# Hyperbolic edge pass: the chain of small operations once for two groups, with a ring of six gather slots

## What was changed

The coefficients are worked out for two groups (a pair, 16 tiles) in one chain, on 128 x 16 values. The gathered rows get six slots in place of four; the two more, and the one-hots that belong to them, lie in room that another layer's tile leaves unused here. On VectorE a pair's sixteen dot products and the next pair's two one-hot operations stand ahead of the pair's chain, and the chain's gaps hold the adds of the pair before. On TensorE a pair's sixteen look-ups come first, then the sixteen sums of the pair before, with the next pair's transposes between them. The stages of ScalarE and TensorE, loops before, are written out.

```diff
-                rows = mb("rows", [128, U, G, XG])
-                onehot_b, onehot = mb("onehot_b", [128, 2, G, P], BF16), mb("onehot", [128, U, G, P])
-                X, V = mb("X", [128, 2, G]), mb("V", [128, 2, G])
-                cols = mb("cols", [128, 2, 13, G])
+                room = S.xT.rearrange("p k n -> p (k n)")
+                rows, onehot = mb("rows", [128, 4, G, XG]), mb("onehot", [128, 4, G, P])
+                last_rows = room[:, 0:PT * XG].rearrange("p (u t c) -> p u t c", u=2, t=G)
+                last_onehot = room[:, PT * XG:PT * (XG + P)].rearrange("p (u t e) -> p u t e", u=2, t=G)
+                X, V = mb("X", [128, 2, 2, G]), mb("V", [128, 2, 2, G])
+                cols = mb("cols", [128, 2, 13, 2, G])
...
                 @block.gpsimd
                 def _(pool):
-                    gather_groups(pool, ends, S.rows, rows, summed, gathered, go)
+                    for n in range(GROUPS):
+                        if n >= RING:
+                            pool.wait_ge(summed, (n - RING + 1) * G)
+                            pool.sem_inc(go, 1)
+                        for t in range(G):
+                            pool.indirect_dma_start(
+                                out=rows_of_pair(n // 2)[:, n % 2, t, :], out_offset=None, in_=S.rows,
+                                in_offset=bass.IndirectOffsetOnAxis(ap=ends[:, n * G + t:n * G + t + 1], axis=0))\
+                                .then_inc(gathered[n % RING], 16)
...
-                        gaps = iter(add[:4] + dots[:LB] + add[4:] + dots[LB:])
+                        gaps = iter([lambda k=k: add_up(k) for k in range((p - 1) * PT, p * PT)] if p else [])
...
-                    pipeline(dve, (0, lambda q: one_hots(dve, S, q, onehot_b, local, selected)),
-                             (0, first_dots), (1, coefs), written_out=True)
+                    select(0)
+                    select(1)
+                    for p in range(PAIRS):
+                        columns(p)
+                        for k in range(p * PT, (p + 1) * PT):
+                            dot(k)
+                        if p + 1 < PAIRS:
+                            select(2 * p + 2)
+                            select(2 * p + 3)
+                        coefs(p)
+                    for k in range((PAIRS - 1) * PT, PAIRS * PT):
+                        add_up(k)
...
-                    pipeline(act, (0, lambda q: widen(act, S, q, 4, onehot_b, onehot, onehot_t, turned, turned_out, 1)),
-                             (1, answer))
+                    widen_one_hots(0)
+                    widen_one_hots(1)
+                    for p in range(PAIRS):
+                        if p:
+                            scale(p - 1)
+                        if p + 1 < PAIRS:
+                            widen_one_hots(2 * p + 2)
+                        answer(p)
+                        if p + 1 < PAIRS:
+                            widen_one_hots(2 * p + 3)
+                    scale(PAIRS - 1)
...
-                    pipeline(pe, (0, lambda q: turn(pe, S, q, 4, onehot_b, selected, turned, turned_out, 1)),
-                             (2, total(range(4))), (0, look_up(range(LB))),
-                             (2, total(range(4, G))), (0, look_up(range(LB, G))))
+                    turn_one_hots(0)
+                    turn_one_hots(1)
+                    for p in range(PAIRS + 1):
+                        if p < PAIRS:
+                            for k in range(p * PT, (p + 1) * PT):
+                                look_up(k)
+                        for k in range((p - 1) * PT, p * PT) if p else ():
+                            if k % PT == 2 and p + 1 < PAIRS:
+                                turn_one_hots(2 * p + 2)
+                            if k % PT == G and p + 1 < PAIRS:
+                                turn_one_hots(2 * p + 3)
+                            total(k)
+                        if p == 0:
+                            turn_one_hots(2)
+                            turn_one_hots(3)
```

More of the change, by code:

```diff
@@ L2216, in _ @@
                     ch.link(dve.tensor_copy(S.x2[:], nodes[:, :, D]))
-            gathered = [sem(f"gathered{u}") for u in range(U)]
+            RING = 6
+            PAIRS = GROUPS // 2
+            PT = 2 * G
+            LB = 3
+            gathered = [sem(f"gathered{u}") for u in range(RING)]
             (go, selected, turned, turned_out, looked_up, dotted, ready, scaled, summed, added,
@@ L2226, in mb, with rows_of_pair, onehot_of, dots_done @@
                     return ctx2.enter_context(nc.sbuf_tensor(f"hyp_{what}", shape, dt))
-                rows = mb("rows", [128, U, G, XG])
-                onehot_b, onehot = mb("onehot_b", [128, 2, G, P], BF16), mb("onehot", [128, U, G, P])
-                onehot_t = mb("onehot_t", [P, 2, G, 128])
-                X, V = mb("X", [128, 2, G]), mb("V", [128, 2, G])
-                Y, wts = mb("Y", [128, 2, G]), mb("wts", [128, 2, G])
-                cols = mb("cols", [128, 2, 13, G])
-                LB = 3
+                room = S.xT.rearrange("p k n -> p (k n)")
+                rows, onehot = mb("rows", [128, 4, G, XG]), mb("onehot", [128, 4, G, P])
+                last_rows = room[:, 0:PT * XG].rearrange("p (u t c) -> p u t c", u=2, t=G)
+                last_onehot = room[:, PT * XG:PT * (XG + P)].rearrange("p (u t e) -> p u t e", u=2, t=G)
+                onehot_b, onehot_t = mb("onehot_b", [128, 2, G, P], BF16), mb("onehot_t", [P, 2, G, 128])
+                X, V = mb("X", [128, 2, 2, G]), mb("V", [128, 2, 2, G])
+                Y, wts = mb("Y", [128, 2, 2, G]), mb("wts", [128, 2, 2, G])
+                cols = mb("cols", [128, 2, 13, 2, G])
+                def rows_of_pair(p):
+                    return last_rows if p % 3 == 2 else rows[:, 2 * (p % 3):2 * (p % 3) + 2]
+                def onehot_of(n):
+                    return last_onehot[:, n % 2] if n % RING >= 4 else onehot[:, n % RING]
+                def dots_done(k):
+                    return 2 * (k // PT + 1) + 2 * (k + 1)
                 @block.gpsimd
                 def _(pool):
-                    gather_groups(pool, ends, S.rows, rows, summed, gathered, go)
+                    for n in range(GROUPS):
[7 more added lines that the diff above has]
+                                .then_inc(gathered[n % RING], 16)
                 @block.vector
@@ L2243, in _ @@
                     ids = BlockIds(nc, dve, blk)
[L2245 to L2270, removed]
-                        gaps = iter(add[:4] + dots[:LB] + add[4:] + dots[LB:])
+                    def select(n):
+                        dve.tensor_tensor(onehot_b[:, n % 2], bc_mid(S.iota[:, 0:P], G),
+                                          bc(local[:, n * G:(n + 1) * G], P), ALU.is_equal).then_inc(selected, 1)
@@ new lines, in columns, with dot @@
+                    def columns(p):
+                        h = p % 2
+                        for n in (2 * p, 2 * p + 1):
+                            dve.wait_ge(gathered[n % RING], (n // RING + 1) * 16 * G)
+                        dve.tensor_copy(wts[:, h], S.edge_w[:, p * PT:(p + 1) * PT].rearrange("p (u t) -> p u t", t=G))\
+                           .then_inc(dotted, 1)
+                        dve.tensor_copy(Y[:, h], rows_of_pair(p)[:, :, :, D]).then_inc(dotted, 1)
+                    def dot(k):
+                        p, u, t = k // PT, k // G % 2, k % G
+                        h = p % 2
+                        dve.wait_ge(looked_up, k + 1)
+                        src = S.ps[:, 5 + k % LB, 0:D + 1]
+                        dve.tensor_copy(X[:, h, u, t:t + 1], src[:, D:D + 1]).then_inc(dotted, 1)
+                        if k >= 2:
+                            dve.wait_ge(dotted, dots_done(k - 2))
+                        dve.tensor_tensor_reduce(junk[:, k % 2, :], src[:, 0:D], rows_of_pair(p)[:, u, t, 0:D],
+                                                 1.0, 0.0, ALU.mult, ALU.add, V[:, h, u, t:t + 1]).then_inc(dotted, 1)
@@ L2273, in fill, with add_up, coefs @@
+                    def add_up(k):
+                        n = k // G
+                        accumulate(dve, S, Group(n, n % U, n // U, n), ids, D + 1, 4, summed, added, [k % G])
+                    def coefs(p):
+                        h = p % 2
+                        gaps = iter([lambda k=k: add_up(k) for k in range((p - 1) * PT, p * PT)] if p else [])
                         def fill():
@@ L2280, in fill_some @@
                                 fill()
-                        c = Chain(dve, coef_step, q.n * COEF)
+                        c = Chain(dve, coef_step, p * COEF)
                         c.meanwhile = fill_some
@@ L2286, in ask @@
                         def ask(work, gap):
-                            if isinstance(q.n, int) and q.n < 2:
-                                jobs.append(work)
+                            jobs.append(work)
                             asked[0] += 1
@@ L2292, in ask @@
```

(55 more changed lines are left out.)

## The program it belongs to

```python
def mobius_add(x, y, c):
    x2, y2 = (_sqnorm(x), _sqnorm(y))
    xy = jnp.sum(x * y, axis=-1, keepdims=True)
    num = (1.0 + 2.0 * c * xy + c * y2) * x + (1.0 - c * x2) * y
    den = 1.0 + 2.0 * c * xy + c * c * x2 * y2
    return num / jnp.maximum(den, MIN_NORM)

def logmap(p, base, c):
    sub = mobius_add(-base, p, c)
    sn = _norm(sub)
    sc = jnp.sqrt(c)
    return 2.0 / (sc * _lam(base, c)) * _artanh(sc * sn) * sub / sn
...
x_src = x[src]
x_dst = x[dst]
msg = logmap(x_src, x_dst, c)
msg = msg * edge_weight[:, None]
agg = jax.ops.segment_sum(msg, dst, num_segments=N)
```

## Where the time went without the edit

| | us |
|---|---|
| time, median of 3 runs (lowest, highest) | 7944.35 (7939.0, 7951.66) |
| the profiled execution: its own time | 7936.81 |
| the profiled execution: span of the trace | 7935.0 |
| the edge pass, from the first gather's start (4460.7) to the last matmul of the sums (starts 5325.5) | 865 |
| GpSimd's wait for TensorE's sums in the steady part, 4520 to 5320 | 284.3 |
| VectorE's wait for TensorE's sums there | 94.8 |

### Profiler output for the unedited kernel

How to read it: one execution, slowest core, us unless ns; L and a number is a source line. 1 busy time by engine, 2 the same in 40 slices (tenths; PEclk the granted TensorE clock), 3 DMA queues, 4 the chain that set the end, 5 groups by cost and what they waited for, 6 DMA issues and landing times. The chain is left out here.

```text
span 7935.0 us, 82677 instructions
## 1 busy us (share of the span) xinstructions
PE 5008.7 (63%) x21442; PEld 3449.5 (43%) x21443; DVE 3977.9 (50%) x11544; ACT 2329.1 (29%) x4547; POOL 3368.1 (42%) x3181
## 2 busy tenths in 40 slices
PE   1215957777773786666687376755996555555585
PEld 0103635555552454444455254543664223332375
DVE  8200026666668344667553477775444334433544
ACT  0002325444442111222221255544332222121122
POOL 4772014555553432667302445530002764676143
PEclk9999978888886788788895577776998777776687
DMA  2102432222322434455403222220002332333423
GB/s 42 31 21 79 137 109 79 85 86 85 87 86 59 132 95 71 150 157 159 111 9 99 74 68 69 68 47 14 13 12 58 91 89 60 94 92 89 109 76 103
DMA packets 377709, 633.66 MB, mean 80 GB/s; under 512 B 130352, under 2 KB 258451, under 8 KB 376033
## 3 DMA queue, kind: packets, MB, share of 16 engines
q0 software_dynamic: 146096, 360.51, 16.1%
q1 hardware_dynamic: 231005, 263.55, 12.7%
q10 hardware_dynamic: 308, 6.40, 0.3%
HBM read 474.19 MB, written 155.98 MB: 79 GB/s over the span
## 5 line engine op out<-in xcount | busy, mean ns | idle before, releaser
L784 POOL DMA_INDIRECT conv_rows<-rows_b,index x832 | 855.4, 1028 | 1234.8 <-SPq L2708 882.5
L816 DVE TENSOR_TENSOR acc<-acc,ps 125x257 f32 (+1 forms) x1664 | 701.0, 421 | 965.2 <-DMA acc<-slots,ffn_slot_of 371.9
L2754 PE MATMUL ps<-conv_rows,conv_weight_of 128*125 128x256 f32 x1664 | 633.4, 519 | 609.9 <-issue 316.3
L784 POOL DMA_INDIRECT gat_rows<-rows,index x416 | 469.2, 1128 | 997.8 <-POOLq L93 467.3
L2754 PEld LDWEIGHTS ps<-conv_rows,conv_weight_of 128*125 128x125 f32 x1664 | 363.8, 246 | 879.4 <-issue 571.1
L532 PE MATMUL ps<-front_L_gnn_W_t,front_attr_t 64*125 64x256 f32 x800 | 377.0, 649 | 413.2 <-issue 383.9
L784 POOL DMA_INDIRECT mpnn_rows<-rows_b,index x416 | 480.2, 1154 | 354.1 <-POOLq L1650 153.8
L333 POOL DMA_INDIRECT records_src<-by_src_edge_stage,by_src_edge_slot x400 | 424.3, 1061 | 446.6 <-DMA by_src_edge_stage<-edge_rows 181.5
L784 POOL DMA_INDIRECT hyp_rows<-rows,index x416 | 421.7, 1014 | 417.8 <-PE ps L2361 284.3
L1024 ACT CAST room<-ps 125x1024 bf16<-125x1024 f32 x416 | 409.6, 1013 | 594.4 <-remote 400.7
L2742 ACT ACTIVATE conv_weight_of<-conv_onehot_b,index 128x125 f32<-128x125 bf16 x832 | 251.5, 386 | 989.3 <-DVE conv_onehot_b L2726 557.1
(11 more groups left out here) (591 smaller groups left out, 10634.8 us busy)
## 6 DMA issues: line engine op xcount, KB each, us to landing
mpnn_edge<-records_src SPq DMA_DIRECT2D x104, 512.0 KB
edge_rows<-front_edge_ring SPq DMA_DIRECT2D x100, 451.5 KB
by_src_edge_stage<-edge_rows SPq DMA_DIRECT2D x100, 451.5 KB
conv_rows<-rows_b,index POOLq DMA_INDIRECT x832
front_attr<-in_edge_attr SPq DMA_DIRECT2D x100, 112.0 KB
rows_b<-acc SPq DMA_DIRECT2D x15, 560.0 KB
second_w<-in_L_ffn_w SPq DMA_DIRECT2D x1, 8192.0 KB
slots<-mlp_y SPq DMA_DIRECT2D x56, 128.0 KB
```

The costliest lines, as they stand in the source:

```text
L784: pool.indirect_dma_start(out=rows[:, n % U, t, :], out_offset=None, in_=table, in_offset=bass.IndirectOffsetOnAxis(ap=ends[:, n * G + t:n ...
L816: dve.tensor_tensor(here, here, S.ps[0:P, t % banks, 0:width], ALU.add).then_inc(added, 1)
L2754: pe.matmul(S.ps[0:P, t, 0:D], weight_of[:, q.slot, t, :], rows[:, q.slot, t, :], start=True, stop=True).then_inc(summed, 1)
```

## Expected

The loop between VectorE and TensorE was taken to bound the edge pass. A pair at about 25 us saves 7 us, over 26 pairs about 180; less start 8 and end 5, net about 165: 7780 us, range 7705 to 7850.

## On the chip

Change in run time: +1.9%.

The changed kernel takes 8102.38 us (median of 8 runs, 8070.47 to 8119.83), the kernel before 7944.64 us (8 runs beside it): the ratio is 1.0189, 95% interval 1.0168 to 1.0209. It is slower by about 158 us. The profiled execution has a span of 8096.5 us. In it the edge pass lasts from 4480.1 us (first gather) to 5486.2 us (last matmul of the sums begins), 1006 us in place of 865.

What follows compares the result with a forecast made beforehand.

Steps and rivals of the forecast that it cites:

- The chain of small operations once per pair instead of once per group: Edge pass, VectorE: 26 of 52 chains go; one chain with eleven adds takes 9 to 11 us a pair.
- A pair takes 25 us: Edge pass: all of a pair's work sums to about 25 us, 7 us less than now, over 26 pairs about 180 us.
- Sixteen dot products in 8 to 10 us: Edge pass, VectorE: a pair's dots, 6.6 us at VectorE's 0.41 us each, take 8 to 10 us because of the look-up matmuls.
- The other terms of the sum: A pair's two one-hots 2.3 us, chain with eleven adds 9 to 11, five adds 2, waits for TensorE's turning 1 to 2.
- Gathers do not bind, as GpSimd mostly waits and six slots leave it a pair ahead: Edge pass, GpSimd: works 390 us of 800, mostly waits for totals, so gathers set no limit; no cost priced.
- The way to the other side: Edge pass: VectorE and TensorE wait in turn, TensorE's clock halves, a pair takes 33 us, about 7985 us; slower given 0.06.
- The start costs 8 us: Start of edge pass: sixteen tiles, not eight, are gathered before the first chain, costing about 8 us.

## Review

### Why the prediction was wrong

The main cause of the loss: TensorE now sums a pair (two groups, 16 tiles) in a row, so two ring slots come free one close behind the other and GpSimd issues sixteen gathers without a pause, where a group's sums freed one slot before and gave it at most eight in the steady part. From about the eighth gather of a run on, the results of TensorE's look-ups (the matmuls that fetch a tile's target rows) reach VectorE's dot products late: three or four times a pair VectorE waits 2.3 to 5.2 us, 11.4 us of a pair's 37.9. Shown by a pause after every fourth gather alone, which turned the changed kernel's ratio to the kernel before from 1.0189 (1.0168 to 1.0209) into 0.9879 (0.9858 to 0.9900), a pair's time from 37.9 to 28.3 us, and 69 waits over 2 us between the dot products of pairs 2 to 23 into none.

- **The chain of small operations once per pair instead of once per group.** Right: on 128 x 16 values it took 11.0 to 11.4 us, at the upper end of the 9 to 11 us forecast, and 26 of 52 chains went. What it replaced was read from one group, 11 us and 3.5 us behind it; over the steady groups it was 11.9 us and 4.1 us, which makes the 16 us of a group.
- **A pair takes 25 us.** Right only where no gathers run beside the look-ups: the second pair, whose look-ups ran beside none, took 25.1 us. The steady pairs took 37.9 us, two groups before 32.1 us.
- **Sixteen dot products in 8 to 10 us.** This is the term that missed: 21.1 us, and the waits of 11.4 us in it are the excess. The other terms of the sum (one-hots, chain, adds, TensorE's transposes; 14 to 17 us together) measured 16.8 us.
- **Gathers do not bind, as GpSimd mostly waits and six slots leave it a pair ahead.** The step that failed. It asked only whether the rows come in time, and they do: GpSimd idles more than half the time. It did not ask what a longer run of gathers does to the other engines while it lasts. With most gathers moved behind the look-ups, and nothing else, the dot products took 7.6 us, but TensorE's sums by target were held up in their place, a pair took 34.6 us, and the ratio stayed at 1.0083.
- **The way to the other side: VectorE and TensorE wait in turn, and TensorE's clock falls to half.** The time did end there, at 8102 us against the 7985 named, and the two did wait in turn, but not for the reason given: what came late was the results of look-ups already done, and the granted clock of the steady part rose from 0.75 to 0.80.
- **The start costs 8 us.** Nearly: from the first gather to the first dot product it took 22.9 us in place of 12.3, so 10.6 us. Then the first pair lost more: 48 gathers ran on beside it, one run for all six slots, its dot products took 45 us and the pair 56.5 us. With the pause after every fourth gather that pair took 28.4 us.

What stays open is the mechanism. Three guesses are ruled out by runs: with the look-ups at a fixed address in place of one from a register a pair still took 36.9 us, with gathers of 8 numbers a row in place of 264 it took 37.4 us, and with TensorE's code as a loop 37.8 us. The DMA is not backed up either: the first run's rows are there 2.4 to 3.3 us after each gather's start, to its end. The traces narrow the place down to the way from TensorE's result to its semaphore: TensorE's late look-ups start 0.14 us after the dot product that they wait for, VectorE's copy starts 0.02 us after the semaphore rises, and at the end of a run three results that were due up to 12.1 us before are signalled 0.04 us apart. Whether the result or only its signal is late, what the gathers' issue shares with it, and why it takes some eight gathers beside a working TensorE (in the first run, with TensorE mostly waiting for rows, 23 were out before the first long wait), was not found.

### What to carry to other kernels

Work done in larger batches frees ring slots in larger batches: the engine that fills them then works in longer bursts, and what the burst does to the others is a cost of its own. Here the pairing of the sums made steady runs of sixteen gathers out of runs of eight, and the two more slots a first run of 48 out of 32; no run changed the number of slots alone. When GpSimd gathers beside dense TensorE work, keep its runs short; here a wait for every fourth gather's landing made a loss of 1.9% a gain of 1.2%. A wait that the trace gives to no engine is best read against the timelines of all the others: of two such waits here, the one of TensorE was in truth for VectorE, and the one of VectorE came and went with the gathers of GpSimd.

### What the runs showed of the hardware that was not expected

- Beside an unbroken run of sixteen gathers, TensorE's results reach VectorE 2.5 to 12.1 us after their end in the profile, mostly one each 3.5 to 5 us, once seven to nine gathers are out and until up to 4 us after the last gather's start. Then the ones held up are signalled together, three within 0.09 us. VectorE's signals are not held up: TensorE's next look-up begins 0.14 us after the dot product that it waits for.
- It holds for look-ups and for sums, for addresses from registers and fixed ones, for gathers of 264 and of 8 numbers a row, for loops and written-out code. With runs of at most four gathers no wait over 2 us is left, though gathers then fill 55% of the time in place of 40%; with runs of at most eight, in the kernel before, four waits of 2.1 to 2.3 us are, all for sums.
- The Trainium skill, SBUF — State Buffer, section "Who interferes with whom", has the sentence "PE and ACT never wait on anyone." It speaks of engines that contend for SBUF, and no run here shows TensorE waiting for SBUF: its look-ups begin 0.14 us after the dot product that they wait for. Yet TensorE's results came late beside the gathers, and the dot products that took 9 us without gathers took 22 with them; whether SBUF has a part in that no run here shows.
